# Routed attention: three early search tiles in the projection stage, an earlier stack load, a later wait for stores

**Profile.** How to read it: one execution, slowest core, us unless ns; L and a number is a source line. 1 busy time by engine, 2 the same in 40 slices (tenths; PEclk the granted TensorE clock), 3 DMA queues, 4 the chain that set the end, 5 groups by cost and what they waited for, 6 DMA issues and landing times. The chain is left out here.

```text
span 1536.0 us, 39431 instructions
## 1 busy us (share of the span) xinstructions
PE 1443.9 (94%) x13111; PEld 469.8 (31%) x13111; DVE 1241.6 (81%) x2687; ACT 1269.0 (83%) x1574; POOL 370.8 (24%) x429
## 2 busy tenths in 40 slices
PE   6997999999999899989999899989999999999999
PEld 3553222222222222222222222222222322222226
DVE  5777888888888788878888788878887888888803
ACT  4553169999999899989999799989998999988991
POOL 5986026200110021100110031001110211004661
PEclk9998579999999999999999999999999999999999
DMA  6535201411322112211221132222221132114443
GB/s 221 178 124 159 58 2 20 96 46 46 67 67 49 38 48 59 56 44 53 61 68 46 48 67 67 49 51 50 54 60 31 53 67 63 36 32 125 63 71 117
DMA packets 86151, 104.16 MB, mean 68 GB/s; under 512 B 30853, under 2 KB 69397, under 8 KB 85154
## 3 DMA queue, kind: packets, MB, share of 16 engines
q1 hardware_dynamic: 67616, 67.93, 17.2%
q0 software_dynamic: 13584, 29.44, 8.6%
q10 hardware_dynamic: 4722, 3.90, 0.9%
HBM read 71.93 MB, written 24.42 MB: 63 GB/s over the span
## 5 line engine op out<-in xcount | busy, mean ns | idle before, releaser
L1199 ACT ACTIVATE probs<-st_ps 128x1024 f32<-128x1024 f32 x1024 | 1017.8, 1038 | 30.2 <-PE st_ps L1423 14.3
L1226 DVE TENSOR_REDUCE chunk_max<-wide_ps 128x1 f32<-128x512 f32 x1276 | 847.2, 685 | 176.7 <-PE wide_ps L1409 165.7
L1438 PE MATMUL o_ps<-probs,vh 128*32 128x256 f32 x8192 | 662.2, 395 | 35.2 <-issue 17.5
L1423 PE MATMUL st_ps<-q_st,k_st 51*128 51x512 f16 x2048 | 639.9, 386 | 0.0
L1409 PE MATMUL wide_ps<-k_st,q_st 48*128 48x512 f16 x1276 | 466.4, 395 | 10.4 <-DVE chunk_max L1226 4.6
L1165 ACT ACTIVATE apart_abs<-wide_ps 128x512 f32<-128x512 f32 x384 | 232.9, 606 | 130.1 <-PE wide_ps L1409 106.9
L1409 PE MATMUL wide_ps<-f_st,q_st 48*128 48x512 f16 x768 | 303.0, 396 | 8.8 <-DVE chunk_max L1226 6.9
L1438 PEld LDWEIGHTS o_ps<-probs,vh 128*32 128x32 f32 x8192 | 162.0, 108 | 390.7 <-issue 332.7
L1232 DVE CUSTOM_DVE_ANT_0 fold_sum<-wide_ps,apart_abs 128x512 bf16<-128x512 f32 x384 | 261.3, 681 | 5.4 <-PE wide_ps L1409 3.2
L1409 PEld LDWEIGHTS wide_ps<-k_st,q_st 48*128 48x128 f16 x1276 | 115.4, 93 | 324.6 <-issue 201.8
L1103 POOL COPY vh<-v_sb 128x256 f32<-128x256 f32 x32 | 12.6, 398 | 800.1 <-ACT o_acc L1185 797.0
(11 more groups left out here) (140 smaller groups left out, 774.1 us busy)
## 6 DMA issues: line engine op xcount, KB each, us to landing
q_st<-qk_parts SPq DMA_DIRECT2D x192, 64.0 KB, 2.7
k_st<-qk_parts SPq DMA_DIRECT2D x192, 64.0 KB, 2.7
qk_parts<-parts SPq DMA_DIRECT2D x16, 512.0 KB, 2.9
ffn_sorted<-y_tile SPq DMA_DIRECT2D x40, 128.0 KB, 2.0
xn<-xn_sb SPq DMA_DIRECT2D x8, 512.0 KB, 4.0
o_t<-o_acc SPq DMA_DIRECT2D x128, 32.0 KB
rden_t<-rden SPq DMA_DIRECT2D x32, 128.0 KB, 2.6
v_sb<-in_L_attn_x_dram SPq DMA_DIRECT2D x4, 1024.0 KB, 9.3
```

What stands on the lines that cost most here:

```text
L1199: nc.scalar.activation(probs[kt % P_BUFS][:, half * (L // 2):(half + 1) * (L // 2)], st_ps[half][:], ACT.Exp, scale=scale).then_inc(exp_do ...
L1226: nc.vector.tensor_reduce(maxima[:, qt, j:j + 1], wide_ps[k % WIDE][:], AX_X, ALU.max).then_inc(wide_read, 1)
L1423: mm = nc.tensor.matmul(st_ps[half][:, c * 512:(c + 1) * 512].rearrange("p (c q) -> p c q", c=2), k_st[u][HALF:HALF + RA, kt * P:(kt + 1) ...
L1438: last = nc.tensor.matmul(o_ps[VW * c:VW * (c + 1), half * OQ:(half + 1) * OQ], vh[u][:, kt, :], probs[kt % P_BUFS][:, q:q + OQ], start=(k ...
```

**Old kernel.**

| what | value |
|---|---|
| median of three runs | 1536.85 us |
| profiled execution: its time, its span | 1537.77 us, 1536.0 us |
| busy share of the span: PE, DVE, ACT, POOL | 94%, 81%, 83%, 24% |
| stage A ends, stage B begins | 148.2 us, 148.5 us |
| PE, DVE, POOL busy from 110 to 130 us | 19.07, 14.44, 19.92 of 20 us |
| DVE busy from 180 to 190 us | 9.50 of 10 us |
| granted PE clock, 110 to 130, 130 to 150, 150 to 210, 220 to 240 us | 1.00, 0.86, 0.50, 1.00 |
| SyncE's wait for the last stores of parts in stage A | 2.8 us, to about 147.5 |

**Computes.**

```python
xn = layernorm(x)
q, k, v = heads(xn @ w_qkv + b_qkv);  q, k = rope(q), rope(k)
w = softmax(q @ k.T / sqrt(16))                      # 2 x 16 heads, 2048 x 2048
attn = (w @ v) @ w_out + b_out
idx = argmax(xn @ sign(tile_sigs).T, -1)             # one of 8 experts for each token
ffn = xn @ W[idx] + b[idx]
out = x + attn + ffn
```

**Modification.**

`EARLY` goes from 1 to 3. The load of the first head's stacks stands at the beginning of SyncE's work for group 5 (`GROUPS + 1`), not group 6. The semaphores of the stores outlive stage A, and SyncE waits for them in stage B behind the loads of the next three heads' stacks. The buffers that these stores read are allocated first in stage A.

```diff
-EARLY = 1
+EARLY = 3
...
+        xn_out, parts_out, fold_out = ([top.enter_context(nc.semaphore(f"{name}{i}")) for i in range(2)]
+                                       for name in ("xn_out", "parts_out", "fold_out"))
...
 def stage_a(...)
+        xn_sb = [sb(f"xn_sb{i}", [P, GT, D]) for i in range(2)]
+        parts = [sb(f"parts{i}", [P, PARTS, MB, GROUP], F16) for i in range(2)]
+        fold_parts = [sb(f"fold_parts{i}", [P, PARTS, KD, 2, GROUP // 2], F16) for i in range(2)]
...
-                if isinstance(G, int) and G == 2 * BODIES - 2:
+                if G == GROUPS + 1:
                     for k in range(2):
                         sp.wait_ge(parts_out[k], 16 * PARTS * GROUPS // 2)
                         sp.wait_ge(fold_out[k], 16 * PARTS * KD)
                     load_stacks(sp, parts_dram, fold_dram, q_st[0], k_st[0], f_st[0], stack_in[0], 0, 0)
...
             bodies(sp, step)
-            for g in range(2):
-                sp.wait_ge(xn_out[g], 16 * BODIES)
-                sp.wait_ge(parts_out[g], 16 * PARTS * BODIES)
-                sp.wait_ge(fold_out[g], 16 * PARTS * KD * B)
...
 def stage_b(...)
             for u in range(1, HEAD_BUFS):
                 load_stacks(sp, parts_dram, fold_dram, q_st[u], k_st[u], f_st[u], stack_in[u], u * DH, 0)
+            for g in range(2):
+                sp.wait_ge(xn_out[g], 16 * TILES // GT // 2)
+                sp.wait_ge(parts_out[g], 16 * PARTS * TILES // GT // 2)
+                sp.wait_ge(fold_out[g], 16 * PARTS * KD * B)
```

More of the change, by code:

```diff
@@ L138, in routed_attention_kernel @@
         ident_h = keep("ident_h", [P, P], F16)
-        stage_a(nc, x, w_qkv, b_qkv, w_out, b_out, sigs_t, bqk_cols, rope, ident, swap, rank, dispatch, token_id,
+        xn_out, parts_out, fold_out = ([top.enter_context(nc.semaphore(f"{name}{i}")) for i in range(2)]
+                                       for name in ("xn_out", "parts_out", "fold_out"))
+        stage_a(nc, xn_out, parts_out, fold_out, x, w_qkv, b_qkv, w_out, b_out, sigs_t, bqk_cols, rope, ident, swap, rank, dispatch, token_id,
                 units, own_head, parts_dram, fold_dram, xn_dram, v_sb, onehot, ident_sb, ident_h, wout_sb, bout_row, dispatch_sb,
@@ L153, in routed_attention_kernel @@
         normed = top.enter_context(nc.semaphore("normed"))
-        stage_b(nc, x, bout_row, ffn_w, ffn_b, parts_dram, fold_dram, xn_dram, id_dram, y_dram, v_sb, ffn_sb, o_t, rden_t, o_acc, den, rden,
+        stage_b(nc, xn_out, parts_out, fold_out, x, bout_row, ffn_w, ffn_b, parts_dram, fold_dram, xn_dram, id_dram, y_dram, v_sb, ffn_sb, o_t, rden_t, o_acc, den, rden,
                 o_moved, rden_done, rden_out, rden_in, normed, rden_dram, onehot, ident_sb, ident_h,
@@ L225, in normalise, with stage_a @@
                                 rden_t[:, c * 512:(c + 1) * 512], ALU.mult).then_inc(normed, 1)
-def stage_a(nc, x, w_qkv, b_qkv, w_out, b_out, sigs_t, bqk_cols, rope, ident, swap, rank, dispatch, token_id,
+def stage_a(nc, xn_out, parts_out, fold_out, x, w_qkv, b_qkv, w_out, b_out, sigs_t, bqk_cols, rope, ident, swap, rank, dispatch, token_id,
             units, own_head, parts_dram, fold_dram, xn_dram, v_sb, onehot, ident_sb, ident_h, wout_sb, bout_row, dispatch_sb,
@@ L277, in stage_a @@
         x_sb = [sb(f"x_sb{i}", [P, GT, D]) for i in range(2)]
-        xn_sb = [sb(f"xn_sb{i}", [P, GT, D]) for i in range(2)]
         xt_sb = [sb(f"xt_sb{i}", [P, KD, GROUP]) for i in range(2)]
@@ L294, in stage_a @@
         roped = [sb(f"roped{i}", [P, GROUP]) for i in range(2)]
-        parts = [sb(f"parts{i}", [P, PARTS, MB, GROUP], F16) for i in range(2)]
         fold = [sb(f"fold{i}", [P, GROUP]) for i in range(2)]
-        fold_parts = [sb(f"fold_parts{i}", [P, PARTS, KD, 2, GROUP // 2], F16) for i in range(2)]
         xt_ps = [ctx.enter_context(nc.psum_tensor(f"xt_ps{k}", [P, GROUP], F32)) for k in range(KD)]
@@ L339, in stage_a @@
         hi_done = sem("hi_done")
-        xn_out = [sem(f"xn_out{i}") for i in range(2)]
         folded_done = sem("folded_done")
@@ L343, in stage_a @@
         fold_lo_done = sem("fold_lo_done")
-        fold_out = [sem(f"fold_out{i}") for i in range(2)]
-        parts_out = [sem(f"parts_out{i}") for i in range(2)]
         lo_done = sem("lo_done")
@@ L846, in _, with stage_b @@
                                  start=True, stop=True).then_inc(early_mm, 1)
-def stage_b(nc, x, bout_row, ffn_w, ffn_b, parts_dram, fold_dram, xn_dram, id_dram, y_dram, v_sb, ffn_sb, o_t, rden_t, o_acc, den, rden,
+def stage_b(nc, xn_out, parts_out, fold_out, x, bout_row, ffn_w, ffn_b, parts_dram, fold_dram, xn_dram, id_dram, y_dram, v_sb, ffn_sb, o_t, rden_t, o_acc, den, rden,
                 o_moved, rden_done, rden_out, rden_in, normed, rden_dram, onehot, ident_sb, ident_h,
```

**Estimate beforehand.** The prediction took a loop of ScalarE, TensorE and GpSimd without slack to bound the first stage, then VectorE alone its end. Terms 2.7 + 1.3 + 1.2 = 5.2 us gave 1542.0 us, range 1537.5 to 1545.0.

**Outcome.** New time over old: 1.0058, so slower.

The changed kernel takes 1546.88 us (median; 1545.75 to 1553.61) against 1537.89 us beside it: ratio 1.0058, interval 1.0041 to 1.0075, 9.0 us slower. A second set on another occasion gave 1546.58 against 1537.79, ratio 1.0061 (1.0040 to 1.0082). The profiled execution took 1547.48 us, its span is 1545.7 us against 1536.0.

What follows compares the result with a forecast made beforehand.

Steps and rivals of the forecast that it cites:

- The direction: Whole kernel: slower by over 0.3% given 0.50, within 0.3% 0.43, faster by over 0.3% 0.07.
- ScalarE's stall: First stage, group 7's normalisation: ScalarE waits for group 5's store to land, near 120.9 instead of starting at 118.19; about 2.7 us.
- TensorE's clock: Opening of the next stage: assumed at half clock either way; no term in the sum.
- everything behind the first scores of stage B: Rest of the kernel after the first scores: no term in the sum.
- Eight more early maxima against two folded tiles: First stage's tail and next stage: eight more maxima cost 5.3 us, two vanished folded tiles give 4.0 back; net plus 1.3 us.
- The later wait for the last stores: End of the first stage: stores already down near 147.5, before VectorE ended at 148.2, so moving their wait gives nothing.
- The bank order: Next stage's opening, 73 banks instead of 81: the first scores wait for two more reads, 1.2 us.

**Why the prediction was wrong.**

The prediction said 1542.0 us, within 1537.5 to 1545.0; measured were 1546.88, 9.0 us over the kernel before where 5.2 had been summed (and that kernel took 1537.89 beside it, 1.0 us more than the 1536.85 that the sum started from). The direction and ScalarE's stall held. Two steps failed: the stall was priced as a plain delay, without TensorE's clock (0.95 us), and everything behind the first scores of stage B was taken to move along unchanged (about 2.4 us). The sum up to the first scores, with every term as measured, is 6.6 us, which would have given 1543.4 us, inside the range.

The main cause is the place of the moved load on SyncE's queue, ahead of group 5's store of normalised rows (`xn`). Fifteen loads take the queue for 7.8 us, so that store leaves at 117.87 instead of 109.77; ScalarE may not overwrite that buffer for group 7 before it lands and idles 5.56 us instead of 2.88. With the load put behind the store, in the same turn and with the same traffic, the idle time is 2.88 us again and the kernel takes 1540.39 us (the kernel before 1539.38 beside it), ratio 1.0004 (0.9990 to 1.0017) against 1.0058. In the traces the stall is 2.68 us and the clock behind it 0.95, together 3.63 of the 6.56 us by which the first scores come later; the early searches and their banks are the other 2.93.

Point by point, with what the traces show up to the first scores:

- The stall of ScalarE: predicted 2.7 us, measured 2.68. Right, by the wait that was named; the close agreement is partly luck, as two errors cancelled. The load held the queue for 7.8 us where 6.9 was put, and the store landed 3.1 us after it left where 4.2 was put; ScalarE went on at 121.03.
- TensorE's clock: the prediction saw the stall as a plain delay. This step failed. TensorE paused 3.13 us, its granted clock then fell from 1.00 to 0.50 (1.2 GHz) from 124.30 to 127.70 us, and the way from the normalisation to the early maxima took 28.15 us instead of 27.20. In all profiled executions with the load ahead of the store it took 28.05 to 28.15; in all others 27.20 or 27.21. The Trainium skill, "TensorE: Matmul & The Clock Gate", section "HAM oscillation — how this bites in real kernels", describes a wait for a transfer that leaves TensorE idle and makes the work behind it start at the lower clock; this trace agrees in the main, with 0.95 us as the price, though here the first 1.1 us behind the pause still ran at full clock (123.16 to 124.30).
- Eight more early maxima against two folded tiles: predicted 5.3 less 4.0, or 1.3 us; measured 5.56 less 3.81, or 1.75. The term was sized by the four early maxima of the kernel before (2.67 us, 0.67 each), two of whose matmuls were done beforehand. The eight others come every 0.695 us ((8.23 - 2.67) / 8): the two banks go to and fro between VectorE and TensorE, and each pair of matmuls at half clock and TensorE's wait for VectorE take 1.39 us (1.20 and 0.19). No run has them at full clock.
- The later wait for the last stores: predicted to give nothing. No run isolates it, but with the load and that wait moved and one early tile, the stretch from the early maxima to stage B is 3.11 us, as before the change: nothing is what it gave there.
- The bank order (with fewer searches in the opening, the first slot's search starts on the bank that VectorE reads last): predicted 1.2 us, measured 1.18. With the opening begun at the third bank, the way from the first head's maximum to the first scores is 13.33 us, as before the change, and not 14.51.
- Sum to the first scores: 2.68 + 0.95 + 1.75 + 1.18 = 6.56 us, and 0.16 us by which this profiled execution began the stretch later: the 6.72 us between 202.11 and 208.82.
- Behind the first scores: the prediction let everything move along unchanged. This is the larger failure: the two profiles differ by 2.9 us more there (1336.8 against 1333.9 us), 2.0 of it by the end of slot 1. Before slot 2 TensorE waits for shift rows that stand on SyncE's queue behind the landing of slot 0's reciprocals. The wait was 1.75 us before and is 3.19 us after, and the granted clock then reads 0.50 from 290 to 295 us. It is longer because TensorE comes to it sooner, 77.2 us behind the first scores instead of 78.4; the rows are there at 80.4 and 80.1. So the loss is hardly the wait itself: from its end to the end of slot 1 it takes 5.11 us at half clock and took 3.36 at full clock, 1.75 more. With the rows of slot 2 sent in front of the reciprocals, from the first scores to the end of slot 1 it takes 80.82 us instead of 85.47, and the kernel takes 1540.68 us, ratio 1.0006 (0.9991 to 1.0021).

The wait before slot 2 is not the change's own: with the rows sent first the kernel before also gets from first scores to the end of slot 1 in 80.66 us instead of 83.49. In the profile of the kernel before the clock stays up after it; in one profile of the changed kernel it halves, and in another, with a wait of 2.06 us and a time of 1541.69 us, it does not. The sum of the late terms is therefore known only in the middle: 9.0 us of the medians less the 6.56, about 2.4 us.

The mean granted clock of each execution says more than the profiles. Fourteen executions of the kernel before on one occasion: the three at 0.963 took 1541.65 to 1544.32 us, the five at 0.969 or 0.970 took 1535.38 to 1538.30. By their middles that is 5.9 us for 0.006, so an estimate is about 1 us for each 0.001. The changed kernel's twelve executions, on two occasions, have 0.958 to 0.967, 0.964 in the middle; the fourteen have 0.968. By the estimate about 4 us of the loss go with TensorE's clock, 0.95 of it in stage A, and the 3 us left are near the 2.4. So the changed kernel does spend more time at half clock; where it does so behind the first scores, and how often before slot 2, two profiles cannot tell.

With all three mended (load behind the store, shift rows first, the opening begun at the third bank) the kernel takes 1536.01 us, ratio 0.9977 (0.9961 to 0.9994): slightly less than the kernel before, though the early tiles still cost 1.75 us up to the first scores. The extra early tiles thus bring nothing of their own; what the trace shows as won there is the stretch from the first scores to the end of slot 1, 81.49 us instead of 83.49, behind the exchange of the shift rows. The kernel before with that exchange alone took ratio 0.9988 (0.9972 to 1.0005), which is not told apart from it.

Open: the load put behind the store and the rows sent first each gained about 8 us by their ratios, more than their stretches in the traces (3.6 and 4.7 us), and together with the bank about 12.5. The same load in front of the store, with one early tile, costs only ratio 1.0018 (1.0001 to 1.0035), about 2.8 us. So the terms do not simply add up in the times, and no share of the 9.0 us belongs to one of them alone. Part of the rest goes with the clock: the middle of the mean clocks is 0.966 with the load behind the store and just under 0.968 with the rows first, where the kernel before has 0.967 beside them, against 0.964 and 0.968 for the change. In the traces the time at half clock behind the first scores is 31.0 to 48.6 us, and behind slot 1 every trace has it at six pauses of TensorE of 2.3 to 3.9 us, 23.9 to 34.9 us in all. Which of this is caused and which is chance was not settled.

**What to carry to other kernels.**

A load put early on a busy queue is paid by what stands behind it: look which buffer the next store of that queue frees, and who waits for it. Moving work from a folded form into a plain one was no saving here, where the same engine bounds both ends; and when the number of uses of a ring of banks changes, look at the seam where the next stage starts again from bank zero. A sum of stalls up to one milestone is not the end of the matter where TensorE's clock can answer a pause: read the clock behind each new pause, and the next waits downstream.

**What the runs showed of the hardware that was not expected.**

- The length of a pause alone does not tell whether TensorE's clock halves: before slot 2 it did after 3.19 us and, with the xn store put ahead of the load, after 2.5 us (clock 0.50 from 285 to 290 us), but did not after 2.7 us with the load moved and one early tile, nor after 2.06 us in the second profile of the changed kernel.
- The clock stays at half through the whole opening although TensorE is busy nearly all the time: 20.00 of 20 us from 160 to 180 us in the changed kernel, at 0.50. It rises only behind the first scores: 0.68 from 210 to 220 us, 1.00 from 220 to 240.
- Fifteen loads issued one after the other keep SyncE's queue for 6.9 us in the kernel before, 0.46 us apart, and for 7.8 us in the changed one, where one of them takes 1.35 us: the store behind them waits for their issue.
